# A first head-dim-8 attention prepared within the cross attention before it, and delta rule outputs spread by TensorE

## What was changed

Three things are done.

1. In the last batch of the cross attention the slots of bank 7 that projected values for a next batch carry the mean and sum-of-squares matmuls of the norms of batches 0 to 2, and the q and k projections of `narrow`'s first batch. GpSimd splits these into bf16 parts, and the packs are loaded. The fourth batch's norm stands within `narrow`'s steps 0 to 3. The packs lie in quarters, so that they fit beside the tiles in use.
2. The outputs of the delta rule: TensorE spreads the states and deltas to a layout of 128 feature rows by 0/1 matrices (row tiles of 32, the batches on one row group each), VectorE multiplies them by q and by the q-k products, one instruction after each block, and TensorE sums and projects them. GpSimd no longer computes outputs. The q-k products and the scaled q reach the new layout by 18 picks of one 128x128 matmul each, where 12 picks of four 32-column matmuls were.
3. Norms chain dependent instructions by the common `link` in place of counted semaphores.

```diff
 
+            EARLY = dict(zip(((2, 1), (3, 1), (4, 1), (4, 3), (5, 1), (6, 1), (6, 3), (7, 1)),
+                             (("m", 0), ("s", 0), ("fq", 0), ("fk", 0), ("m", 1), ("s", 1), ("m", 2), ("s", 2))))
+            f_scr = reg2[:, 2048 + 2048:6144].rearrange("p (s t) -> p s t", s=4)
+            f_cent, f_dev = x_vc[:, 2, 0:T], x_vc[:, 2, T:2 * T]
+            f_normed, f_squared, f_rooted = sem("f_normed"), sem("f_squared"), sem("f_rooted")
+
...
+                def early(use):
+                    kind, b = use
+                    free7(use)
+                    if kind == "m":
+                        e.wait_ge(sem("bank7_read"), at7["out", b])
+                        lhs, rhs = wt["centre"], x_aux[:, b, :]
+                    elif kind == "s":
+                        e.wait_ge(f_squared, b + 1)
+                        lhs, rhs = ones, f_dev
+                    else:
+                        e.wait_ge(sem("load_wC"), 16)
+                        e.wait_ge(f_normed, b + 1)
+                        lhs, rhs = wt["f_Wq" if kind == "fq" else "f_Wk"], x_cur[:, b, :]
+                    e.matmul(ps[:, 7, :], lhs, rhs, start=True, stop=True).then_inc(sem("bank7_written"), 1)
 
                 def v_proj(b, j, bank):
...
+            def f_root(e, b, written, count, read):
+                e.wait_ge(written, count)
+                e.activation(f_dev, ps[:, 7, :], ACT.Ln, bias=v("eps5")).then_inc(read, 1)
+                e.wait_ge(read, (at7["s", b] if b < B - 1 else 2))
+                e.activation(f_dev, f_dev, ACT.Exp, scale=-0.5).then_inc(f_rooted, 1)
+
+            def f_square(e, b, written, count, read):
+                e.wait_ge(written, count)
+                if b:
+                    e.wait_ge(f_normed, b)
+                e.tensor_copy(f_cent, ps[:, 7, :]).then_inc(read, 1)
+                e.wait_ge(read, (at7["m", b] if b < B - 1 else 1))
+                e.tensor_tensor(f_dev, f_cent, f_cent, ALU.mult).then_inc(f_squared, 1)
+
+            def f_scale(e, b):
+                e.wait_ge(f_rooted, b + 1)
+                e.tensor_tensor(x_cur[:, b, :], f_cent, f_dev, ALU.mult).then_inc(f_normed, 1)
...
+                    early_read(i)
...
                     i.then_inc(sem("ctx_keys"), 1)
+                    if n == XP - 2:
+                        e.wait_ge(sem("pv_done"), 16)
+                        e.wait_ge(sem("ctx_keys"), n + 1)
+                        early_split[0](e)
+            early_split = []
...
+                    if early is not None and step == 0:
+                        e.wait_ge(*b2_done)
+                        e.matmul(ps[:, 7, :], wt["centre"], x_aux[:, B - 1, :], start=True, stop=True).then_inc(written, 1)
+                    if early is not None and step == 2:
+                        e.wait_ge(f_squared, B)
+                        e.wait_ge(b7_read, 1)
+                        e.matmul(ps[:, 7, :], ones, f_dev, start=True, stop=True).then_inc(written, 1)
...
+                    if early is not None and step == 1:
+                        f_square(e, B - 1, written, 1, b7_read)
+                    if early is not None and step == 3:
+                        f_scale(e, B - 1)
...
+                def split_0(e):
+                    split(e, 0, (0, 1))
+                    e.wait_ge(split_q, 4)
+                    e.wait_ge(split_k, 4)
+                early.append(split_0)
...
+            b3_res = narrow(0, x_cur, [(f_normed, b + 1) for b in range(B)], x_aux, "b3", "wC", "f_Wq", "f_Wk", "f_Wv",
+                            "f_Wo", bias_v="f_bv", early=early_split)
...
-OUT_OPS = 4 + 2 * BL
+OUT = ((0, 32), (32, 32), (64, 32), (96, 16), (112, 16))
+OUT_OPS = 2 * 4 + BL
+OUT_LAG = 8
...
+                def wide(g, matrix, rhs):
+                    e.wait_ge(sem("b4_picked"), g - 1)
+                    e.matmul(ps[:, 6 + g % 2, :], matrix, rhs, start=True, stop=True).then_inc(sem("b4_pick"), 1)
...
+                    for oc, step in out_steps.get(n_, ()):
+                        output(e, oc, step)
+                for oc, step in out_steps["tail"]:
+                    output(e, oc, step)
...
+            out_steps = {}
+            for oc, (n0, size) in enumerate(OUT):
+                at_ = n0 + size + (OUT_LAG if size == 32 else 4)
+                for step in range(OUT_OPS + 1):
+                    where = at_ + step + (6 if step == OUT_OPS else 0)
+                    out_steps.setdefault(where if where < NB else "tail", []).append((oc, step))
+
+            def out_bank(oc):
+                return ps[:, 4 + oc % 4, :].rearrange("p (b t) -> p b t", b=B)
+
+            def output(e, oc, step):
+                n0, size = OUT[oc]
+                blks, t0, t1 = slice(n0, n0 + size), n0 * BL, (n0 + size) * BL
+                if step == OUT_OPS:
+                    e.wait_ge(sem("b4_mixed"), oc + 1)
+                    e.tensor_tensor(x_aux[:, :, t0:t1], out_bank(oc)[:, :, 0:size * BL], x_cur[:, :, t0:t1],
+                                    ALU.add).then_inc(sem("b4_h"), 1)
+                    return
+                if step == 0:
+                    e.wait_ge(sem("b4_spread"), oc + 1)
+                    if oc:
+                        e.wait_ge(sem("b4_mixed"), oc)
+                if step < 8:
+                    a, j = divmod(step, 4)
+                    state_ = ps[:, 0:B, a * 128:a * 128 + size * BL].rearrange("p b (n j) -> p b n j", j=4)[:, :, :, j]
+                    o = e.tensor_tensor(o_prod[:, step, :, 0:size * BL].rearrange("p b (n i) -> p b n i", i=BL),
+                                        q_wide[a][:, :, blks, :],
+                                        state_.unsqueeze(3).to_broadcast([128, B, size, BL]), ALU.mult)
+                else:
+                    s_ = step - 8
+                    delta = ps[:, 0:B, 256:256 + size * BL].rearrange("p b (n i) -> p b n i", i=BL)
+                    o = e.tensor_tensor(o_own[:, s_, :, 0:size, s_:], qk_of(s_)[:, :, blks, :],
+                                        delta[:, :, :, 0:BL - s_], ALU.mult)
+                o.then_inc(sem("b4_oprod"), 1)
...
-                e.wait_ge(sem("b4_picked"), PICKS)
-                for ch in range(NCB - 1):
+                e.wait_ge(sem("b4_picked"), GQ)
+                e.memset(reg2[:, 8 * M:12 * M], 0.0)
+                for ch in range(2, NCB):
                     for a in range(2):
-                        e.wait_ge(scan[a], 3 * CB * ch + 3 * CB)
-                    if ch + 2 < NCB:
-                        vset(ch + 2)
-                    outputs(e, ch, sem("b4_out"), OUT_OPS * ch)
+                        e.wait_ge(scan[a], 3 * CB * (ch - 1))
+                    vset(ch)
...
+                def spread(out_, j, rhs_of):
                     for b in range(B):
+                        rows = slice(32 * b, 32 * b + 32)
+                        i = e.matmul(out_(b), wt["spread"][rows, j * 128:j * 128 + 128], rhs_of(rows), start=(j == 0),
+                                     stop=(j == 3), skip_group_check=True)
+                    return i
+                for oc, (n0, size) in enumerate(OUT):
+                    blks, cols_ = slice(n0, n0 + size), size * BL
+                    for a in range(2):
+                        e.wait_ge(state[a], n0 + size - 1)
+                    if oc:
+                        e.wait_ge(sem("b4_oprod"), OUT_OPS * oc)
+                    for a in range(2):
                         for j in range(4):
-                            i = e.matmul(ps[:, b, cols_], wt["o_s"][:, (b * 4 + j) * 128:(b * 4 + j + 1) * 128],
-                                         o_tok[:, cols_, j], start=(j == 0), stop=(j == 3))
-                        if ch == NCB - 1:
-                            i.then_inc(sem("b4_mix"), 1)
+                            spread(lambda b: ps[:, b, a * 128:a * 128 + cols_], j,
+                                   lambda rows: hist[rows, blks, :, 4 * a + j])
+                    for a in range(2):
+                        e.wait_ge(scan[a], 3 * (n0 + size) - 1)
+                    for j in range(4):
+                        i = spread(lambda b: ps[:, b, 256:256 + cols_], j, lambda rows: neg_delta[rows, blks, :, j])
+                    i.then_inc(sem("b4_spread"), 1)
+                    if oc >= 4:
+                        e.wait_ge(sem("b4_h"), oc - 3)
+                    for step in range(OUT_OPS):
+                        e.wait_ge(sem("b4_oprod"), OUT_OPS * oc + step + 1)
+                        if step < 8:
+                            lhs, rhs = wt["o_wide"][:, step % 4 * 128:step % 4 * 128 + 128], o_prod[:, step, :, 0:cols_]
+                        else:
+                            lhs = wt["o_own"]
+                            rhs = o_own[:, step - 8, :, 0:size, :].rearrange("p b n i -> p b (n i)")
+                        i = e.matmul(out_bank(oc)[:, :, 0:cols_], lhs, rhs, start=(step == 0),
+                                     stop=(step == OUT_OPS - 1), skip_group_check=True)
```

(83 more changed lines are left out.)

226 lines of the change are left out of this document (93 added, 133 removed).

## The program it belongs to

```python
x = layernorm(x + L0_attn(x))                  # convolution, decay scan
x = layernorm(x + L0_xattn(ctx, x))            # 16 heads of 64, keys: 32 ctx rows and x
x = layernorm(x + L0_ffn(x))                   # q, k, v: 16 heads of 8; then experts
x = layernorm(x + L1_attn(x))                  # gated delta rule, then gated FFN
x = layernorm(x + L1_xattn(x, ctx, ctx))
x = layernorm(x + L1_ffn(x))

# L1_attn's recurrence, per batch and head (S is 8 x 8), 512 tokens
def step(S, inp):
    q_, k_, v_, b_, a_ = inp
    S = a_[..., None, None] * S
    pred = jnp.einsum('bhkv,bhk->bhv', S, k_)
    S = S + k_[..., :, None] * (b_[..., None] * (v_ - pred))[..., None, :]
    o = jnp.einsum('bhkv,bhk->bhv', S, q_)
    return (S, o)
```

## Where the time went without the edit

| what | value |
|---|---|
| time, median of 3 runs | 1970.0 us (1968.31 to 1970.97) |
| profiled execution, its own time | 1965.9 us |
| its span | 1964.1 us, 24329 instructions |
| TensorE busy | 1632.1 us (83%) |
| VectorE busy | 1356.1 us (69%) |
| ScalarE busy | 947.4 us (48%) |
| GpSimd busy | 399.6 us (20%) |
| mean granted TensorE clock | 0.91 |
| chain that ended last | PE 69%, DVE 19%, issue 5%, ACT 5% |

### One profiled run, no edit

One profiled execution on the slowest core, in us unless ns is written; L12 is line 12 of the kernel. 1 busy time (PEld: TensorE's weight loads), 2 busy tenths in 40 slices (PEclk: granted clock), 3 DMA queues, 4 the chain that ended last, 5 costly groups with the idle time before them and its releaser, 6 DMA issues.

```text
span 1964.1 us, 24329 instructions
## 1 busy us (share of the span) xinstructions
PE 1632.1 (83%) x7740; PEld 744.5 (38%) x7740; DVE 1356.1 (69%) x3081; ACT 947.4 (48%) x2039; POOL 399.6 (20%) x572
## 2 busy tenths in 40 slices
PE   6799999999999779999899663222688599979998
PEld 2344544544555322222344211222333255534443
DVE  7476767766767568885673699999577677743333
ACT  2565655646556326667334655333234165653333
POOL 0000000000000012200475003555012222104443
PEclk9999999999999959999999886555699799989999
DMA  4000000000000051230000000000100523000000
GB/s 185 1 1 1 1 1 1 1 1 1 1 1 1 20 123 42 56 91 2 1 1 0 1 1 1 1 1 1 65 0 1 122 75 81 11 2 0 1 0 22
DMA packets 19769, 44.91 MB, mean 23 GB/s; under 512 B 3836, under 2 KB 12988, under 8 KB 18876
## 3 DMA queue, kind: packets, MB, share of 16 engines
q1 hardware_dynamic: 18300, 40.62, 7.2%
q10 hardware_dynamic: 1344, 2.75, 0.7%
HBM read 33.33 MB, written 9.44 MB: 22 GB/s over the span
## 4 chain that ended last, share of the span: by engine, by line
PE 69%; DVE 19%; issue 5%; ACT 5%; DMA 1%; POOL 1%; SPq 0%; ACTq 0%; POOLq 0%; DVEq 0%
PE ps L529 7%; PE ps L495 7%; PE ps L843 6%; PE ps L507 6%; PE ps L823 5%; PE ps L862 5%; PE ps L479 3%; DVE arena L1551 3%; PE ps L1240 3%; PE ps L1241 3%; PE ps L1128 3%; PE ps L1248 3%; PE ps L1139 3%; DVE arena L1569 2%; DVE reg L1557 2%
## 5 line engine op out<-in xcount | busy, mean ns | idle before, releaser
L989 DVE TENSOR_REDUCE stat<-ps 128x1 f32<-128x512 f32 (+3 forms) x512 | 279.0, 581 | 97.9 <-PE ps L847 48.3
L918 ACT ACTIVATE arena<-ps 128x512 f32<-128x512 f32 (+3 forms) x512 | 246.6, 515 | 144.3 <-PE ps L862 74.1
L611 ACT ACTIVATE arena<-ps,stat 128x544 f32<-128x544 f32 x256 | 180.4, 710 | 218.8 <-DVE stat L650 218.8
L650 DVE TENSOR_REDUCE stat<-ps 128x1 f32<-128x544 f32 x256 | 173.4, 719 | 143.2 <-PE ps L495 142.4
L843 PE MATMUL ps<-arena 72*128 72x512 bf16 (+3 forms) x512 | 183.7, 367 | 37.9 <-DMA arena<-b_parts 34.6
L862 PE MATMUL ps<-arena 75*128 75x512 bf16 (+3 forms) x512 | 177.3, 350 | 8.4 <-ACT arena L918 6.0
L1637 PE MATMUL ps<-cent,reg 128*128 128x64 f32 x256 | 56.7, 406 | 148.1 <-POOL cent L1605 134.8
L495 PE MATMUL ps<-arena 64*128 64x272 f32 x1024 | 153.1, 417 | 13.3 <-ACT arena L611 11.6
L529 PE MATMUL ps<-arena 128*64 128x512 f32 (+1 forms) x640 | 158.0, 606 | 6.1 <-DVE arena L670 5.5
L619 ACT COPY arena<-ps 128x512 f32<-128x512 f32 x256 | 136.9, 593 | 9.0 <-PE ps L507 9.0
L507 PEld LDWEIGHTS ps<-wA_sb,arena 128*128 128x128 f32 x1024 | 113.3, 141 | 67.7 <-issue 66.9
(11 more groups left out here) (297 smaller groups left out, 2932.1 us busy)
## 6 DMA issues: line engine op xcount, KB each, us to landing
arena<-b_parts SPq DMA_DIRECT2D x168, 96.0 KB
b_parts<-arena SPq DMA_DIRECT2D x64, 128.0 KB, 1.8
reg<-wM_dram SPq DMA_DIRECT2D x1, 3072.0 KB, 9.8
arena<-b_parts ACTq DMA_DIRECT2D x24, 96.0 KB
reg<-wD_dram SPq DMA_DIRECT2D x1, 2153.0 KB, 12.6
reg<-wB_dram SPq DMA_DIRECT2D x1, 2048.0 KB, 11.3
reg<-wM_dram SPq DMA_DIRECT2D x1, 2048.0 KB, 15.9
wF_sb<-wF_dram SPq DMA_DIRECT2D x1, 1476.0 KB, 19.7
```

What stands on the lines that cost most here:

```text
L611: e.activation(prob_of(P, r).rearrange("p (a k) -> p a k", a=2), score_banks(r), ACT.Exp, bias=x_neg[:, at_:at_ + 1], accum_out=x_sums[:, ...
L650: e.tensor_reduce(x_neg[:, n % 4:n % 4 + 1], score_banks(r), AX.XY, ALU.max, negate=True).then_inc(sem("max_done"), 1)
L918: e.activation(p_t[:, m % 8, q0:T], ps[:, S1 + m % S2, q0:T], ACT.Exp).then_inc(exp_done, 1)
L989: e.tensor_reduce(nm[:, G % 2, u // 4, u % 4:u % 4 + 1], ps[:, step % S1, 0:keys(u)], AX.X, ALU.max, negate=True).then_inc(max_done, 1)
```

## Timing with the edit

The kernel now needs 1.5% less time.

The changed kernel takes 1938.88 us (median of 4 runs, 1934.13 to 1939.58), the kernel before 1969.15 us over the same 4 occasions: ratio 0.9846, 95% interval 0.9826 to 0.9866, so 30 us less, 26 to 34. The profiled execution took 1938.96 us.

A forecast was written before the change was run, and what follows sets the result against it. TensorE ends the cross attention's chain, then idles through a 28.0 us handover; VectorE bounds the delta rule scan. The handover's terms sum to about -19 us, scan and tail changes cancel: 1952 us, 8 in 10 between 1934 and 1970.

The forecast's parts named there:

- the contention: Delta rule scan: GpSimd's outputs cost VectorE about 50 us; without them a block takes 1.18 us instead of 1.62.
- Together the two cancel: Delta rule: scan 200 us against about 207 at the present pace, tail about 20 against 15.1, so about even.
- output products and additions in it: Delta rule scan: VectorE takes over GpSimd's outputs, about 8 us for 32 blocks, 30 us before the scan ends.
- GpSimd's copies of v: Delta rule scan: the copies GpSimd still makes were to cost 6 us.
- more and wider picks: Delta rule scan: six more picks were to cost 5 us.
- wait for the fourth group's spread: Delta rule scan's end: VectorE waits for nearly all of 48 small matmuls, 8 us at an estimated 0.17 us each.
- The tail: After the delta rule scan: spread 8, mixing 10 and 1.5 us, about 20 us, against 15.1 us before.
- its rival: Delta rule spread: each small matmul costs 0.44 us, as the 16 of 7.10 us did before; slower had chance 0.14.
- The slower way: Small matmuls at 0.44 us add 13 us each to stall and tail; with GpSimd's split, about 1979 us; slower 0.14.
- The handover: Cross attention's end: 28.0 us of norm, split and DMA go, less about 3 us for the fourth batch's norm.
- a clock kept up: Start after the cross attention: without idle TensorE its clock should stay up, some 2 us gained.
- The price in the cross attention: Last cross attention batch: eight fp32 matmuls of 0.86 us, some 7 us, and 1 us for VectorE's reads.

## Review

### Why the prediction was right, and where its sum was off

The forecast was 1952 us with a range of 1934 to 1970, faster; measured were 1938.9 us. Direction and range hold, but the gain is 30 us and not 18, and most of it came from the other half of the change. The forecast expected 19 us from the attention prepared within the cross attention and next to nothing from the delta rule. In the traces the first gave 10.5 us (26.2 gained at the handover, 15.7 lost in the last batch), and the delta rule about 20. Two errors of opposite sign partly made up for each other; that the time fell within the range is in part luck.

**Main cause of the outcome, shown: GpSimd no longer slows VectorE in the delta rule.** Before, GpSimd computed the delta rule's outputs while VectorE went through the blocks, and stretched VectorE's own instructions. With GpSimd's outputs simply left out of the kernel before, the scan of 128 blocks fell from 203.9 to 153.1 us. The block's products, each with two operands in SBUF, went from 335 to 218 and from 332 to 260 ns; the reductions, with one operand, stayed at 214 to 227 ns. The forecast had put the contention at about 50 us from the pace of the last blocks, 1.18 us; that was right. This is what the Trainium skill states in "SBUF — State Buffer", section "SBUF: two separate sides": a VectorE instruction with two SBUF inputs and a GpSimd instruction that reads SBUF take one pair of ports in turn, each for its whole length. The traces agree: 49.4 of the 50.8 us are in the products. The products that VectorE took over have one operand in PSUM, and GpSimd is nearly silent beside them.

**"Together the two cancel": the step that failed.** The forecast gave the scan 200 us, 7 less than by the pace before, and its tail (from the scan's end to the next norm) 20, about 5 us more than before, so that the delta rule half came out about even. Measured with this half alone: 1948.6 us against 1969.4, 21 us less. In the changed kernel the scan takes 183.6 us, against 203.9, and the tail 16.0, against 15.7. The terms on top of the 151 us of 128 blocks at 1.18 us:

| term of the scan | forecast us | measured us |
|---|---|---|
| output products and additions in it | 30 | about 26 (0.59 to 0.69 us for a full pass, 0.94, 0.50, 0.33 and 0.30 us for the shorter four) |
| GpSimd's copies of v | 6 | near 0 (5.0 us of copies; VectorE's first product stays at 220 ns) |
| more and wider picks | 5 | 4 (19 blocks in 26.4 us, 1.39 us each) |
| wait for the fourth group's spread | 8 | 3.2 (idle to 1337.65; VectorE did one more block while the third group was mixed) |

They add up to 184 us. The tail: spread 5.4 us for 8 forecast, mixing 7.2 for 10, the rest 3.4 for 1.5. The 48 small matmuls of 64 columns took 3.06 us at a granted clock of 1.00 and 5.37 us at 0.50, 0.064 and 0.112 us each; the forecast had estimated 0.17, and its rival 0.44, which is what the 16 full-height matmuls of the same 64 columns took each before, at 0.50. Row tiles of 32 ran side by side better than the forecast gave them credit for. The Trainium skill has this in "TensorEngine Tiling (Array Packing)", section "Key Properties": tiles load weights and multiply in parallel. The trace agrees: each of the 48 fp32 matmuls is two multiplies with a weight load each; at 1.00 a multiply lasts about 0.29 us and a load 0.19 us, and all 96 of either pass in 3.06 us.

**The slower way: not taken.** Had a small matmul of the spread cost 0.44 us, the wait for the fourth group's spread and the tail would have grown by 13 us each. They cost a quarter of that at the half clock, and less at the full one.

**The handover: right.** The forecast was 28.0 us of norm, split and loads gone, less 3 us for the last norm within the score steps, and 2 us back from a clock kept up: 27 us. Measured 26.2 us: the score steps up to the same point took 21.1 us after and 19.3 before, 1.8 us more where 1 was forecast. The clock was kept up for a start only, 1.00 in the 9 us behind the projections and 0.50 from 702 to 714 us, as in the matching stretch before. How the 1.8 us divide between the norm and the clock no run shows.

**The price in the cross attention, "some 7 us" for eight added matmuls "and 1 us for VectorE's reads", was too small by half.** The last batch takes 15.7 us more, in the changed kernel and with the prepared attention alone. TensorE in the last batch, before and after (stretch, its length, busy time of TensorE, its weight loads, VectorE, ScalarE and GpSimd, granted clock, share of DMA, GB/s):

```profile
552.22:668.35 116.13, 111.82 (x623) 56.97 (x624) 76.06 (x153) 61.23 (x148) 1.65 (x8) 1.00 0.00 1
555.34:687.12 131.78, 120.97 (x639) 60.26 (x639) 86.43 (x164) 65.46 (x154) 9.03 (x16) 0.99 0.11 27
```

It is busy 9.2 us longer and idle 6.5 us longer. Of the busy time 1.5 us are the clock's, for one head pair ran at 0.92; the other 7.7 us are the eight matmuls, which were priced well. What was missing are the idle time and the clock. The waits of TensorE add up to 12.4 us in the last batch against 5.6 before, and three waits of 2.1 to 2.2 us were not there before: bank 7 carries one thing after another, and the next q or k projection starts only when VectorE has read the mean or the prepared q out of it, which stands behind two maxima in VectorE's order. Cutting the added matmuls and the norm's instructions to a quarter of their width left 8.8 of the 15.7 us in place, and these three waits nearly whole, 5.7 us of 6.5. GpSimd's split is not what TensorE waits for: with the split put one head pair later, the pair that got it took 18.99 us, against 19.00 without, at the same clock. That the order is the reason is read from the chain of waits; another place in VectorE's order was not tried.

**Nothing in the forecast: the clock elsewhere.** The norm behind the delta rule does the same work and takes 3.3 us less. Before and after:

```profile
1397.14:1413.69 16.55, 13.11 (x21) 5.30 (x22) 6.87 (x11) 7.63 (x11) 0.00 (x0) 0.72 0.06 25
...
1369.54:1382.83 13.29, 9.09 (x21) 3.77 (x22) 6.88 (x10) 7.41 (x11) 0.00 (x0) 1.00 0.61 237
```

The gain is TensorE's: it was busy 9.09 us at a granted clock of 1.00 in place of 13.11 at 0.72. In the 16 us ahead of it TensorE was busy 14.7 us after, with spread and mixing, and 7.1 us before. With the delta rule half alone the stretch took 13.31 us at 1.00. But that half alone doesn't fix it. In the five traces with the new delta rule the stretch took 13.3 us at 1.00 four times and 15.0 us at 0.89 once; in the three with the old one it took 16.55 and 16.76 us at 0.72 and 0.71, and 14.39 us at 0.87 with the prepared attention alone. So the gain goes mostly with the new delta rule, and its size differs between executions. Two other stretches of unchanged code went the other way in the one profiled execution: 3.1 us ahead of the last batch (0.52 granted in 90 to 103 us, 0.66 in 90 to 100 us before) and 3.5 us at the start of the second attention of head dimension 8 (0.50 in place of 0.80). With the prepared attention alone the first was 0.5 us, and in the changed kernel with the split one pair later, where all code up to there is that of the changed kernel, it was 0.1 us. So the first belongs to the execution and not to the change; why the clock fell in either was not settled.

**The halves together.** The delta rule part alone gave 20.9 us and the prepared attention alone 14.4, together 35 us against 30 measured; the intervals are 16 to 29 and 8 to 17 us, so that this is no sign of a loss between them. Both carry the norms' common link; its own effect was not measured.

### What to carry to other kernels

A second engine's work is not free because it runs beside the critical one: compare the pace of the critical engine's own instructions with and without it. Here some 95 us of output work on GpSimd cost VectorE 51 us, and VectorE with TensorE's help did it in 26, with 3 us of waiting. A slot in a shared PSUM bank costs its matmul and the wait of the next writer for the reader, here 7.7 us and 6.5 us for eight slots; look where the read stands in the reader's order as well as where the matmul stands. Small matmuls in separate row tiles are priced by how many pass in a stretch, here 48 in 3.06 us, not by the length of one. Before a difference of 1 to 3 us is put down to an edit, compare the granted clock of the stretch in both traces.

### What the runs showed of the hardware

- A VectorE instruction that loses to GpSimd shows no wait; it is longer. The mean of a 128x64 product with two SBUF operands was 335 ns in the kernel with GpSimd's outputs and 218 without; reductions of 128x72 stayed at 214 and 218. An instruction with one SBUF operand and an SBUF result was hit too: the scaling of 128x544 took 848 ns on average in the 20 us with GpSimd's split and 500 otherwise. What sets it apart from the reductions was not tested.
- An fp32 matmul of 512 columns took 1.78 us when its columns were gathered in token order from a tile laid out by position in the block, and 1.11 us when they lay side by side, in one stretch at a granted clock of 1.00 (TensorE, timeline of the changed kernel: start us, duration us, line, instructions, two to a matmul). The step between neighbouring columns is 2 KB in the slow ones; that this is the reason was only argued.

```profile
1177.12 2.22 PE L1525 MATMUL ps<-reg 128*128 128x512 f32 x4 [0.16 <-ACT arena L1566]
...
1180.61 14.21 PE L1525 MATMUL ps<-dev,reg 128*128 128x512 f32 x16
```

- A head pair of the cross attention in which TensorE waited for about 2.1 us in one piece ran at a granted clock of 0.92 in some executions and at 1.00 in others, for the same instructions. At 0.92 the pair took 1.5 us longer (20.41 and 18.91, 21.74 and 20.26, 20.40 and 18.90 us); in the last of these the matmul right behind the wait took 2.04 us in place of 1.10. In the kernel before, without such waits, the last batch ran at 1.00 throughout.
